# Flamingo-style block on 8 cores: the first jobs reordered, the constants loaded in two parts, the query weights of four head pairs stored twice side by side

**Profile.** The page is one execution under the profiler, slowest core; times in us unless marked ns, Lnnn a source line. Parts: engine busy times, 40 slices in busy tenths (PEclk is TensorE's granted clock), DMA queues, the critical chain, the costliest instruction groups (busy, mean ns, idle before and its releaser), DMA issues.

```text
span 287.7 us, 5901 instructions; the slowest of 8 cores (277.7 to 287.7 us)
## 1 busy us (share of the span) xinstructions
PE 252.4 (88%) x2041; PEld 191.1 (66%) x2041; DVE 198.8 (69%) x490; ACT 180.0 (63%) x507; POOL 95.2 (33%) x150
## 2 busy tenths in 40 slices
PE   3489999999999999699996989569898989898980
PEld 1143565666667657599994767468787878797860
DVE  0265278876857574898575786777878887888754
ACT  2131467666646443557966855678888988787850
POOL 1059660341000048799100000004435352626001
PEclk9999999999979999999999999859999999999997
DMA  6992000000005149700000000000000000000000
GB/s 114 277 289 60 0 0 5 0 2 0 0 2 210 82 149 405 299 0 2 0 3 0 2 0 2 1 0 2 0 2 3 3 0 2 0 3 2 0 2 19
DMA packets 2924, 14.01 MB, mean 49 GB/s; under 512 B 496, under 2 KB 752, under 8 KB 2512
## 3 DMA queue, kind: packets, MB, share of 16 engines
q1 hardware_dynamic: 2896, 13.64, 14.6%
HBM read 13.51 MB, written 0.13 MB: 47 GB/s over the span
## 4 chain that ended last, share of the span: by engine, by line
PE 72%; DVE 12%; ACT 6%; issue 4%; DMA 3%; POOL 1%; SPq 1%; POOLq 0%; DVEq 0%; ACTq 0%
PE ps L878 10%; PE ps L890 9%; PE ps L682 6%; PE ps L915 6%; PE ps L665 6%; PE ps L654 6%; PE ps L786 3%; DMA cst<-in_cst 3%; PE ps L767 2%; DVE r_nm L1557 2%; PE ps L580 2%; PE ps L593 2%; DVE w L1563 2%; PE ps L956 2%; DVE parts L1570 1%
## 5 line engine op out<-in xcount | busy, mean ns | idle before, releaser
L1203 ACT ACTIVATE pq<-ps,r_nm 128x256 f32<-128x256 f32 (+1 forms) x112 | 56.0, 511 | 4.5 <-DVE r_nm L1557 3.3
L878 PE MATMUL ps<-kpad,parts 128*128 128x256 f32 (+1 forms) x224 | 47.1, 331 | 4.6 <-DVE kpad L1666 2.4
L1557 DVE TENSOR_REDUCE r_nm<-ps 128x2 f32<-128x512 f32 (+1 forms) x64 | 43.6, 685 | 9.4 <-PE ps L878 9.1
L890 PE MATMUL ps<-cst,pq 128*128 128x128 f32 x256 | 40.2, 281 | 6.2 <-DVE w L1563 5.2
L1093 ACT ACTIVATE pq<-ps,nm 128x508 f32<-128x508 f32 x32 | 22.0, 687 | 30.0 <-DVE nm L1386 29.8
L890 PEld LDWEIGHTS ps<-cst,pq 128*128 128x128 f32 x256 | 29.8, 144 | 11.7 <-issue 6.1
L878 PEld LDWEIGHTS ps<-kpad,parts 128*128 128x128 f32 x224 | 32.2, 199 | 7.7 <-issue 7.4
L507 POOL TENSOR_SCALAR kpad<-k_hi 32x256 fp32r<-32x256 f32 x40 | 16.3, 407 | 45.0 <-ACT k_hi L1230 27.3
L1209 ACT COPY w<-ps 128x512 f32<-128x512 f32 x32 | 18.8, 589 | 11.9 <-PE ps L890 11.4
L1563 DVE COPY w<-ps 128x512 f32<-128x512 f32 x32 | 21.9, 685 | 3.5 <-PE ps L890 3.5
L1203 ACT ACTIVATION_READ_ACCUMULATOR pq<-ps,r_nm 128x1 f32 x112 | 23.2, 207 | 0.0
(11 more groups left out here) (230 smaller groups left out, 534.8 us busy)
## 6 DMA issues: line engine op xcount, KB each, us to landing
raw<-in_raw SPq DMA_DIRECT2D x1, 3840.0 KB, 18.6
w<-in_w1T SPq DMA_DIRECT2D x1, 2048.0 KB, 7.5
w<-in_w2T SPq DMA_DIRECT2D x1, 2048.0 KB, 10.2
probs<-in_up SPq DMA_DIRECT2D x2, 512.0 KB, 11.2
cst<-in_cst SPq DMA_DIRECT2D x1, 524.0 KB, 9.4
w_qo<-in_w_qo SPq DMA_DIRECT2D x2, 256.0 KB, 9.8
w_qo<-in_w_qo SPq DMA_DIRECT2D x1, 512.0 KB, 11.7
w_kvc<-in_w_kv SPq DMA_DIRECT2D x2, 192.0 KB, 8.1
```

The lines of the kernel that those rows point to most:

```text
L878: last = mm(ps[:, score_bank(i, u), nk * n:nk * n + nk], qs[:, g, 128 * t:128 * t + 128], all_keys(r, part, 4 * g + j), start=(part == 0), ...
L890: last = pe.transpose(ps[:, 2 + u % 2, 128 * n:128 * n + 128], pq[:, at % 4, 128 * n:128 * n + 128], ident)
L1203: last = a.activation(pq[:, place % 4, nk * n:nk * n + nk], ps[:, score_bank(i, u), nk * n:nk * n + nk], ACT.Exp, bias=r_nm[:, t, h:h + 1] ...
L1557: v.tensor_reduce(r_nm[:, t, 4 * g + at[0]:4 * g + at[-1] + 1], ps[:, score_bank(i, u), :].rearrange("p (n k) -> p n k", n=len(at)), AX.X, ...
```

**Timings so far.**

| | before |
|---|---|
| time, median of 3 (lowest to highest) | 288.27 us (288.01 to 290.19) |
| time of the profiled execution | 289.54 us |
| its span, slowest core (core 4) | 287.7 us |
| spans of cores 0 to 7 | 285.9, 279.0, 280.0, 282.9, 287.7, 277.7, 281.2, 285.1 us |
| busy share on core 4: PE, DVE, ACT, POOL | 88%, 69%, 63%, 33% |
| granted PE clock, core 4, from 15 to 27 us and from 36 to 60 us | 1.00 and 1.00 |
| data moved in the first four slices of 7.2 us | 114, 277, 289, 60 GB/s |
| the transfer of cst, 524 KB, from issue to landing, core 4 and core 5 | 9.41 and 6.31 us |

**Reference program.**

```python
x = x + tanh(g_xattn[0]) * L0_xattn(layernorm(x), ctx)   # the stage of the change
x = x + tanh(g_ffn[0])   * moe_ffn(layernorm(x))         # 8 experts, top 2
x = x + tanh(g_xattn[1]) * L1_xattn(layernorm(x), ctx)
x = x + tanh(g_ffn[1])   * six_attention_nodes(layernorm(x))

# L0_xattn: 16 heads of 64, x is [256, 128], ctx is [512, 96], rank 32
q = x @ Wq + x @ q_down @ q_up * (alpha_q / 32)
k = ctx @ Wk + ctx @ k_down @ k_up * (alpha_k / 32)      # first 508 rows of ctx
v = ctx @ Wv + ctx @ v_down @ v_up * (alpha_v / 32)
out = softmax(q k^T / 8) @ v                             # per head
# the last 4 rows of ctx have keys and values of their own (Wk_ipa, Wv_ipa)
out = out + softmax(q k_ipa^T / 8) @ v_ipa
return out @ Wo + bo + out @ o_down @ o_up * (alpha_o / 32)
```

**Patch.** FIRST_JOBS and the banks are new; DVE takes `lk:1` and `lq:1` behind the first two row maxima. `down` is loaded in two parts (the first 32 rows ahead, which the first products read), and cst in two parts: columns 664 on (exponents, identity, x) where all of it was loaded, and columns 0 to 663 behind the last of the query weights. The tanh of the gates and two small scalings wait for that second part and move behind the first jobs. The fold of `lq:0` writes each head's 64 columns into a new place, twice side by side, so that a query job of the first four pairs is two matmuls of 128 columns of weights, where it was four of 64.

```diff
-C_POW, C_IOTA = 78, 80
+C_IOTA = 80
 C_BO0, C_BO1, C_LG, C_LB = 152, 280, 408, 536
-C_IDENT, C_X = 664, 792
+C_POW, C_IDENT, C_X = 664, 666, 794
...
-FIRST_JOBS = "lk:0 lq:0 k:0 x:0 k:1 q:0 lv:0 q:1 lk:1 lq:1"
+FIRST_JOBS = "lk:0 lq:0 lk:1 k:0 lq:1 x:0 k:1 q:0 q:1 lv:0"
+FIRST_BANKS = (2, 3, 4, 0, 5, 1, 6, 7, 2, 3)
+
+FOLD_LATER = "lk:1 lq:1"
...
-WIDE_JOBS = 9
+BY_ACT = ("v", "x")
+
+DVE_FIRST = [f for f in jobs_in(FIRST_JOBS) if f[0] not in BY_ACT and f not in jobs_in(FOLD_LATER)]
+DVE_JOBS = DVE_FIRST + jobs_in(FOLD_LATER) + [f for w in range(UNITS0) for f in jobs_at(w) if f[0] not in BY_ACT]
+ACT_JOBS = [f for f in JOBS if f[0] in BY_ACT]
...
-    return 2 + m % 6 if m < WIDE_JOBS else 4 + m % 4 if m < MID_JOBS else 4 + m % 2
+    return FIRST_BANKS[m] if m < len(FIRST_BANKS) else 4 + m % 4 if m < MID_JOBS else 4 + m % 2
...
+        wq_twice = w1T[:, 2 * ID0:3 * ID0]
...
 
         def released(f):
 
-            by_act = lambda kind: kind in ("v", "x")
-            by = [by_act(kind) for kind, _ in JOBS[:JOB[f] + 1]]
-            return (Z["job_act"], sum(by)) if by_act(f[0]) else (Z["job_dve"], len(by) - sum(by))
+            return (Z["job_act"], ACT_JOBS.index(f) + 1) if f[0] in BY_ACT else (Z["job_dve"], DVE_JOBS.index(f) + 1)
...
 
-            sp.dma_start(down_all[:], T["down"]).then_inc(Z["in_down"], 16)
+            sp.dma_start(down_all[0:RANK, :], T["down"][0:RANK, :]).then_inc(Z["in_down0"], 16)
...
             in_up_of(0, RANK)
+            sp.dma_start(down_all[RANK:128, :], T["down"][RANK:128, :]).then_inc(Z["in_down"], 16)
             in_half(wk, T["w_kv"][:, 0:ID0], 0, "in_k0")
             sp.dma_start(ctxT, T["ctxT"]).then_inc(Z["in_ctx"], 16)
             in_half(wki, T["w_ipa"][:, 0:ID0], 0, "in_ik0")
-            sp.dma_start(cst[:], T["cst"]).then_inc(Z["in_cst"], 16)
+            sp.dma_start(cst[:, C_POW:C_ALL], T["cst"][:, C_POW:C_ALL]).then_inc(Z["in_cst"], 16)
             in_half(wq, T["w_qo"][:, 0:ID0], 0, "in_q0")
             in_up_of(2, 128)
             sp.dma_start(wv, T["w_kv"][:, ID0:2 * ID0]).then_inc(Z["in_v"], 16)
             in_half(wk, T["w_kv"][:, 0:ID0], 1, "in_k1")
             in_half(wki, T["w_ipa"][:, 0:ID0], 1, "in_ik1")
             in_half(wq, T["w_qo"][:, 0:ID0], 1, "in_q1")
+            sp.dma_start(cst[:, 0:C_POW], T["cst"][:, 0:C_POW]).then_inc(Z["in_csr"], 16)
             in_up_of(3, 128)
...
                 if n < 2:
-                    pe.wait_ge(Z["in_down"], 16)
+                    pe.wait_ge(Z["in_down0"], 16)
                     pe.wait_ge(in_up[n], 16)
...
                     pe.wait_ge(*released(("lq", 0)))
                     pe.wait_ge(*released(("x", 0)))
                     for s in range(2):
-                        w = wq[:, 128 * n + 64 * s:128 * n + 64 * s + 64]
-                        for half in range(2):
-                            last = mm(bank[64 * half:64 * half + 64, N * s:N * s + N], w, xnT[:], start=True, stop=True,
-                                      skip_group_check=True, tile_position=(0, 64 * half))
+                        h = 2 * n + s
+                        last = mm(bank[:, N * s:N * s + N], wq_twice[:, 128 * h:128 * h + 128], xnT[:], start=True, stop=True)
                     return last
...
                 if w >= 2:
                     pe.wait_ge(Z["a_exp"], w - 1)
+                elif w == 1:
+                    pe.wait_ge(*released(("x", 0)))
                 for kind in "kq":
...
                     a.copy(v0[:, k, 512 * h:512 * h + 512], bank).then_inc(Z["job_act"], 1)
                 else:
                     a.copy(xnT[:], bank[:, 0:N]).then_inc(Z["job_act"], 1)
-                    a.activation(tanh_g[:], cst[:, C_GX:C_GX + 4], ACT.Tanh).then_inc(Z["gates_tanh"], 1)
 
             def exp0(w):
...
                 job_part(f)
             for w in range(LEAD0):
                 exp0(w)
+            act.wait_ge(Z["in_csr"], 16)
+            a.activation(tanh_g[:], cst[:, C_GX:C_GX + 4], ACT.Tanh).then_inc(Z["gates_tanh"], 1)
             for w in range(UNITS0):
                 if w % 2:
...
                 ins.then_inc(ready_sem, 1)
 
 
+            dve.wait_ge(Z["in_down0"], 16)
...
                 rows = (D, CD, CD, D)[n]
                 w = (wq, wk, wv, wo_flat)[n][:, 512 * h:512 * h + 512]
                 dve.wait_ge(Z[(f"in_q{h}", f"in_k{h}", "in_v", "in_o")[n]], 16)
+                if f == ("lq", 0):
+
+                    heads = lambda a: a.rearrange("p (h d) -> p h d", d=DH0)
+                    twice = wq_twice.rearrange("p (h o d) -> p h o d", o=2, d=DH0)
+                    link(v.scalar_tensor_tensor(twice[:, :, 0, :], heads(ps[:, job_bank(JOB[f]), :]), down_all[:, L_ALPHA:L_ALPHA + 1],
+                                                heads(w), ALU.mult, ALU.add))
+                    return v.tensor_copy(twice[:, :, 1, :], twice[:, :, 0, :])
                 return v.scalar_tensor_tensor(w, ps[0:rows, job_bank(JOB[f]), :], down_all[0:rows, L_ALPHA + n:L_ALPHA + n + 1], w,
                                               ALU.mult, ALU.add)
...
                 link(v.tensor_copy(rsum[:], bank[:, N:2 * N]))
                 v.tensor_tensor(outT[:, j, :], bank[:, 0:N], rsum[:], ALU.mult).then_inc(Z["pair_out"], 1)
 
-            first = jobs_in(FIRST_JOBS)
-            job_part(first[0])
+            job_part(DVE_FIRST[0])
             dve.wait_ge(Z["in_cst"], 16)
             ln_stats(lambda t: x_in[:, t, :], ln_var[0])
             ln_apply(lambda t: x_in[:, t, :], ln_rstd[0], xn_ready[0])
 
+            for f in DVE_FIRST[1:]:
+                job_part(f)
+            for w in range(LEAD0):
+                row_max(w)
+            for f in jobs_in(FOLD_LATER):
+                job_part(f)
+            dve.wait_ge(Z["in_csr"], 16)
             v.tensor_scalar(cst[:, C_XQ:C_XK], cst[:, C_XQ:C_XK], SCALE1, None, ALU.mult)
             ew_k = cst[:, C_EW:C_EW + 3 * NODES].rearrange("p (c n) -> p c n", n=3)[:, :, 1]
             v.tensor_scalar(ew_k, ew_k, SCALE1, None, ALU.mult)
-            for f in first[1:]:
-                job_part(f)
-            for w in range(LEAD0):
-                row_max(w)
             for w in range(UNITS0):
                 if w % 2 == 0:
                     copy0_even(w)

```

More of the change, by code:

```diff
@@ L309, in build @@
         names = (
-            "in_cst in_ctx in_xw in_down in_k0 in_k1 in_v in_q0 in_q1 in_o in_iv in_ik0 in_ik1 in_w1 in_w2 in_raw in_be stored "
+            "in_cst in_csr in_ctx in_xw in_down0 in_down in_k0 in_k1 in_v in_q0 in_q1 in_o in_iv in_ik0 in_ik1 in_w1 in_w2 in_raw in_be stored "
             "pool_const split_done bias_const bias_rest wo_gated gates_tanh dve_chain pool_chain "
@@ L1050, in xT_copy @@
                 a.copy(xnT[:], ps[:, bank, c0:c0 + N]).then_inc(xnT_ready[l], 1)
+            act.wait_ge(Z["in_down0"], 16)
             act.wait_ge(Z["in_down"], 16)
```

**Forecast.** The prediction took the slowest core's serial opening to about 36 us as the bound, with PE nearly always busy after it; 4.8 us from products and x, 3 and 1.5 from PE's clock, sum 9.3, giving 279 us, range 274 to 284.

**Effect.** The edit saved 2.4% of the run time.

| | before | after |
|---|---|---|
| time, median (lowest to highest), 4 runs each | 288.61 us (288.01 to 290.19) | 281.96 us (281.28 to 282.34) |
| ratio, 95% interval | | 0.976 (0.972 to 0.980) |
| the profiled execution, its slowest core's span | 289.54, 287.7 us | 282.28, 280.4 us |
| spans of the eight cores in it | 277.7 to 287.7 us | 275.6 to 280.4 us |

The kernel became faster by 6.65 us. The longest span fell by 7.3 us and the shortest by 2.1 us: the cores came closer together. Here is the chain of waits of the slowest core after, core 4 again (start us, time us, what it stood on); its lines answer to those of the earlier trace rows.

What follows compares the result with a forecast made beforehand.

Steps and rivals of the forecast that it cites:

- The two late LoRA products (lk:1 and lq:1) off PE's chain, 3.65 us: Opening, PE ahead of the first score: moving these products into PE's wait for cst takes 3.65 us off the chain.
- x 1.2 us earlier: Opening loads: some 340 KB of cst go behind other loads, so x lands about 1.2 us earlier at 277 GB/s.
- The doubled query weights, counted as nothing: Query jobs on PE: wider weights should be worth little, as a job takes 1.91 us and its product stays; counted nothing.
- The new order keeps PE busy from the first product, so the fast level comes before the first score: PE in the opening: almost gapless work brings 2.4 GHz before the first score; 3 us and 1.5 us hang on it.
- Slow work between the first two scores behind the first transposition, 3 us saved: Core 4, between scores at 30.22 and 36.35 us: some six us of slow PE work shrink by half, 3 us.
- 1.5 us more in the opening: Opening on PE's fast clock: shrinks by 1 to 2 us more, until DVE's folds and splits limit it; 1.5 summed.
- the way to the other side: First exp waits behind DVE's folds, PE pauses and stays slow, later stages absorb the rest: 287 us; no separate chance given.
- The sum, 9.3 us on core 4: Core 4's total gain: 4.8 + 3 + 1.5 = 9.3 us, about what core 5 has shorter already.

**Why the prediction was right on the time, and wrong on what keeps the clock.**

The time came out 3 us above the forecast of 279 us and inside its range, 274 to 284 us, in part by luck: 4.5 of the 9.3 us summed up for core 4 hung on the clock, and the reason given for the clock did not hold.

The main cause of the gain: before the change some of the eight cores, three in the profiled execution, brought PE to 2.4 GHz only at 33 to 35 us, and the slowest of eight is the time. After it all eight do so at 18.5 to 21.4 us. A single swap does that: with the values' LoRA product lv:0 put behind the second query job and nothing else changed, the kernel took 283.54 us, 0.976 (0.971 to 0.980) of before, and not one of 32 core spans was above 283 us, where 24 of 48 of before beside it were. The whole change took 281.96 us, also 0.976 of the before beside it. How much the rest of the change adds to the swap wasn't measured side by side.

- **The two late LoRA products (lk:1 and lq:1) off PE's chain, 3.65 us: 3.82 us less on the profiled slowest core, but most of it is the clock's.** From the turned x to the first transposition core 4 took 13.65 us before and 9.83 us after. But the five cores of before that were fast in time took only 10.3 to 11.3 us. With the swap alone, where the products are still on the chain, the mean of the eight cores is 10.7 us; with the whole change it is 9.5 us. So on a core that is fast in time, the products and their folds are worth about 1.2 us.
- **x 1.2 us earlier: mis-sized, 0.64 us on core 4 and 0.5 us on the mean of the eight cores.** One core doesn't tell: with the new order and the loads as before core 4 turned x 0.70 us earlier, too. The means over eight cores, of one execution each, are 14.6 us before and 14.1 us with the whole change, 13.6 us with down and cst loaded in two parts and nothing else changed, and 15.0 us with the new order alone. It gave little time: with the loads alone in two parts the kernel took 287.72 us, 0.999 (0.994 to 1.003) of before. The mean core gained 0.9 us, the late cores stayed.
- **The doubled query weights, counted as nothing: right.** On core 4 two query jobs take 3.63 us after, where twice 1.91 us made 3.82 before. Back to back with the weights as before, in the kernel with the swap alone, they took 3.64 us on core 7, slow nearly to their end.
- **"The new order keeps PE busy from the first product, so the fast level comes before the first score": this step failed.** The level did come, but not for that reason. With the late products done a second time, early, on the kernel before, PE on one core was idle for 0.54 us from 4.54 to 27.5 us and still slow until 32.9 us; the kernel took 288.38 us. With these products left out of the new order, so that PE had little to do early, all cores were fast by 23.5 us. What decided it was which jobs stood behind one another once x was there. Late cores came only in kernels where lv:0 stood between the two query jobs and the two late products stood behind them. With q:0 and q:1 back to back and nothing else changed, all cores were fast by 22.3 us. With lv:0 put back between them in the new order, where the late products stand early, the last core was fast at 24.5 us, and the kernel took 284.41 us. Why the two together miss the level, and why only on some cores, stays open.
- **Slow work between the first two scores behind the first transposition, 3 us saved, and 1.5 us more in the opening: mis-sized.** The stretch between the two scores shrank from 6.13 to 5.15 us on core 4, by 0.98 us, and the opening by the 3.82 us above, where 3.65 and 1.5 us were forecast. PE paused for 2.23 us ahead of the first transposition, while DVE did a query split, a fold and a row maximum; the granted clock then read 0.50 from 24.80 to 28.20 us. The prediction had named this pause as the way to the other side; it cost part of the gain on four cores, not all of it. With eight matmuls put into the pause no core fell back there, but the time stayed, 282.32 us: the slowest of eight was then another core.
- **The sum, 9.3 us on core 4: 7.3 us measured.** Up to the second of the two scores it gained 5.52 us (36.35 to 30.83). The other 1.8 us came later: before, the granted clock of core 4 averaged 0.97 from 60 to 120 us, which is 1.8 us of full speed, and after it 1.00. That the change has a part in this isn't shown.

The Trainium skill (TensorE: Matmul & The Clock Gate, section "What's actually happening") says that "the default state is throttled, and activity releases the throttle", and that the chip's clock control does not start anew with the kernel. The traces fit the second without showing it: cores 0 and 2 of before turned x at 14.6 and 14.5 us in the same program and rose at 33.1 and 20.3 us. With the first they agree in part, as in the kernel with the late products done a second time, early, a PE that the profile shows busy from 4.54 us on stayed slow until 32.9 us.

**What to carry to other kernels.**

Read all cores, not the slowest alone: where spans of the same program differ by 10 us, compare when each one's matmuls of the same shape become fast, and the change to make may be the order of two jobs rather than the removal of work. Don't take busy time for the fast clock; look at the durations, and at which jobs follow one another ahead of the step. When the time is the slowest of eight, a change is worth what it does to the slowest ones: the split loads alone took 0.9 us off the mean core, and the time was 0.999 of before.

**What the runs showed of the hardware that was not expected.**

- One program, eight cores, and two outcomes: the first rise at 15.7 to 24.5 us or at 32.4 to 34.7 us, and nothing between, in the profiled executions of all the kernels here. PE busy for 23 us with 0.54 us of idle time was no guard against the later one. Why lv:0 between the query jobs makes a core miss the level when the late products follow, whether by PE's wait ahead of it or by the kind of matmuls, was not taken apart; on one late core with the split loads alone PE had no idle time at all from 14.42 us, the turned x, to the first transposition's pause, so the wait is not needed for it.
- A pause of 2.23 us was followed by 3.4 us at half clock on core 4, while core 0, whose pause was 1.87 us, kept the fast level: its granted clock read 1.00 from 18 to 31.6 us. The length of the pause alone doesn't tell: in the kernel before, core 6 paused for 1.27 us ahead of its first transposition and read 0.50 for 3.4 us from 27.2 us on, while with the new order alone core 1 paused for 2.10 us and didn't fall back there.
- In the kernel with the filled pause a scaling of 4 columns on DVE took 2.12 us on core 4, from 23.98 us on, where it takes 0.32 us on core 4 after; POOL's subtraction of 1024 columns ran from 23.72 for 2.35 us, and the two ended within 0.03 us of each other. Only the coincidence is shown here.
